# Mixing the modes on two diagonal quarters of the array, with the weights loaded ahead and a product per pair of mirrored modes

**Profiler page.** How to read it: one execution, slowest core, us unless ns; L and a number is a source line. 1 busy time by engine, 2 the same in 40 slices (tenths; PEclk the granted TensorE clock), 3 DMA queues, 4 the chain that set the end, 5 groups by cost and what they waited for, 6 DMA issues and landing times.

```text
span 2379.4 us, 61113 instructions
## 1 busy us (share of the span) xinstructions
PE 2216.2 (93%) x21212; PEld 1625.6 (68%) x21212; DVE 1805.4 (76%) x2714; ACT 1984.9 (83%) x3700; POOL 1612.6 (68%) x916
## 2 busy tenths in 40 slices
PE   5999999999992587999999999999999999999998
PEld 4777777777782575666666666666666666666665
DVE  4888888888867155887887887886787787787777
ACT  5888888888863326999999989988989989989988
POOL 4766666676643025777777777777777777777776
PEclk9999999999996787999999999999999999999999
DMA  7777777777736421666666665666666666666666
GB/s 206 203 200 205 200 198 207 198 201 197 207 95 138 100 56 54 186 182 182 186 178 193 180 187 170 192 178 183 190 178 184 188 178 182 190 177 189 190 189 186
DMA packets 808889, 421.41 MB, mean 177 GB/s; under 512 B 20912, under 2 KB 807344, under 8 KB 807472
## 3 DMA queue, kind: packets, MB, share of 16 engines
q1 hardware_dynamic: 808624, 417.86, 61.9%
HBM read 283.56 MB, written 134.22 MB: 176 GB/s over the span
## 4 chain that ended last, share of the span: by engine, by line
PE 42%; DMA 10%; SPq 4%; issue 3%; ACT 3%; DVE 1%; ACTq 0%; POOLq 0%; POOL 0%; DVEq 0%
PE g_ps L1009 30%; DMA out<-xbuf 9%; PE y_ps L1001 7%; PE v_ps L989 5%; SPq L188 2%; SPq L916 1%; PE v_ps L977 1%; ACT gx L1077 1%; DMA xbuf<-x 1%; DVE g_ps L1169 1%; ACT g_ps L1090 1%; ACT g_ps L1083 1%; ACT p_hi L1064 0%; DVE xbuf L1163 0%; ACT v_sb L1070 0%
## 5 line engine op out<-in xcount | busy, mean ns | idle before, releaser
L1009 PE MATMUL g_ps<-p_hi,stencil 128*128 128x512 f32 x2048 | 852.2, 416 | 6.3 <-DVE xbuf L1192 3.7
L950 POOL TENSOR_TENSOR p_lo<-pairs,p_hi 128x1032 fp32r<-128x1032 f32 x256 | 617.1, 2411 | 309.2 <-ACT p_hi L1064 309.2
L1009 PE MATMUL g_ps<-p_lo,stencil 128*128 128x512 f32 x2048 | 818.1, 399 | 0.0
L1009 PEld LDWEIGHTS g_ps<-p_hi,stencil 128*128 128x128 f32 x2048 | 387.1, 189 | 284.1 <-POOL p_lo L950 135.5
L945 POOL TENSOR_TENSOR pairs<-xbuf 128x1032 f32<-128x1032 f32 x256 | 488.3, 1907 | 53.1 <-POOL p_lo L950 30.3
L1192 DVE SCALAR_TENSOR_TENSOR xbuf<-xbuf,rows,g_ps 128x256 f32<-128x256 f32 x1024 | 434.1, 477 | 87.1 <-ACT g_ps L1090 70.3
L1169 DVE TENSOR_TENSOR g_ps<-gx,g_ps 128x512 f32<-128x512 f32 x512 | 348.4, 695 | 171.2 <-ACT g_ps L1083 164.6
L290 POOL TENSOR_TENSOR m_lo<-xbuf,m_hi 128x512 fp32r<-128x512 f32 x256 | 305.7, 1194 | 225.2 <-ACT m_hi L400 224.0
L1009 PEld LDWEIGHTS g_ps<-p_lo,stencil 128*128 128x128 f32 x2048 | 387.7, 189 | 81.6
L1090 ACT ACTIVATE g_ps<-g_ps,rows 128x256 f32<-128x256 f32 x1024 | 406.0, 446 | 41.8 <-DVE g_ps L1169 25.5
L481 DVE TENSOR_REDUCE rows<-square 128x1024 f32 (+1 forms) x256 | 311.1, 1215 | 116.1 <-ACT square L432 116.1
(11 more groups left out here) (120 smaller groups left out, 2412.6 us busy)
## 6 DMA issues: line engine op xcount, KB each, us to landing
xbuf<-x SPq DMA_DIRECT2D x256, 512.0 KB, 5.2
xbuf<-x SPq DMA_DIRECT2D x512, 256.0 KB, 3.2
out<-xbuf SPq DMA_DIRECT2D x512, 256.0 KB, 3.5
xbuf<-weights SPq DMA_DIRECT2D x8, 800.0 KB, 11.4
wmix<-weights SPq DMA_DIRECT2D x8, 800.0 KB, 13.9
second_sb<-second SPq DMA_DIRECT2D x1, 1230.0 KB, 8.4
mats_sb<-mats SPq DMA_DIRECT2D x1, 704.0 KB, 6.6
first_sb<-first SPq DMA_DIRECT2D x1, 32.0 KB, 5.6
```

The lines of the kernel that those rows point to most:

```text
L950: nc.gpsimd.tensor_tensor(p_lo[:, r % 2, :, 0:W + 1], pairs[:, r % 2, :, 0:W + 1], p_hi[:, r % 2, :, 0:W + 1].bitcast(FP32), ALU.subtract) ...
L1009: mm = nc.tensor.matmul(g_ps[h][:, axis], stencil[:, m, :], p[:, r % 2, 4 * h:4 * h + 4, o:o + W], start=n == 0, stop=n == len(todo) - 1)
```

**Timings so far.**

- median of 3 runs: 2379.87 us (2378.97 to 2386.64)
- the profiled execution's own time: 2381.43 us
- its span in the profile: 2379.4 us
- PE busy: 2216.2 us (93%)
- ACT busy: 1984.9 us (83%)
- DVE busy: 1805.4 us (76%)
- POOL busy: 1612.6 us (68%)
- moved by DMA: 421.41 MB, mean 177 GB/s

**Reference program.**

```python
def _gn(v, G=32, eps=1e-5):            # 64 channels: a group is two neighbouring channels
    ...
    return ((g - m) / jnp.sqrt(s + eps)).reshape(v.shape)

def compl_mul2d(x1, x2):               # _neg_freq: index a -> -a modulo 20, on both axes
    x1n, x2n = _neg_freq(x1), _neg_freq(x2)
    t1 = jnp.einsum('bixy,ioxy->boxy', x1, x2 + x2n)
    t2 = jnp.einsum('bixy,ioxy->boxy', x1n, x2 - x2n)
    return 0.5 * (t1 + t2)
...
x_ht = dht_2d(x)                                    # normalised 2-D Hartley transform
out_modes = compl_mul2d(x_ht[:, :, :20, :20], weights1)
out_ht = zeros(B, Cout, H, W).at[:, :, :20, :20].set(out_modes)
return idht_2d(out_ht)
...
# x is (32, 64, 128, 128) float32, weights (64, 64, 20, 20) float32
x = x + spectral_layer(_gn(x), weights)
x = x + depthwise_sobel_magnitude(_gn(x))
```

**Change tried.** All 64 output channels' weights stand in the lower and again in the upper partitions, as they lie in memory; `mix`'s loads are moved into pass 1's block, into buffers that pass 1 has finished with. A product has 64 rows and 64 columns; the lower partitions (planes of even batch entries) use one quarter of the array, the upper ones the quarter diagonal to it, in turn. A pair of mirrored modes has two products for each quarter, into the same place of PSUM. Also: the sums and differences are formed for half of the modes, the statistics' matmuls of 15 of the 16 tiles are issued within the tile loop, those of the last behind the second axis, the broadcast is made per group of two channels, and `coef` is cleared only where it stays zero.

```diff
-WIDE = 4
+WIDE = 8
+GPL = 2
...
+            bufs = pass1_buffers(sb, ctx)        # freed before wmix is laid over them
+            wmix = sb(mixing, "wmix", [128, C, MM])
...
 def pass1 ... sync:
+            def weights(n):
+                o = slice(n * WCH, (n + 1) * WCH)
+                for q in range(2):
+                    sp.dma_start(wmix[C * q:C * (q + 1), o], w_i[:, o, :]).then_inc(w_in[n], 16)
+
+            weights(0)
+            sp.wait_ge(pe_second, TILES + 1)
+            weights(4)
+            sp.wait_ge(summed, TILES * HALVES + 2)
+            sp.wait_ge(fold_done, TILES * CHUNKS)
+            sp.wait_ge(pe_mirror, TILES * HALVES + 2)
+            weights(1)
+            weights(2)
+            sp.wait_ge(tile_done, TILES)
+            weights(3)
+            sp.wait_ge(pe_second, TILES + 2)
+            for n in range(5, PIECES):
+                weights(n)
...
 def pass1 ... tensor:
+                    if k == 5 and not is_first(i):
+                        stats(i - 1)
...
-            for t in range(TILES):
-                if t == TILES - 1:
-                    pe.wait_ge(tile_done, TILES)
-                for a in range(2):
-                    mm = nc.tensor.matmul(t_ps[0][:, a, t:t + 1], rows[:, a, t, :], mat("ones")[:, 0:1],
-                                          start=True, stop=True, skip_group_check=True)
-            mm.then_inc(stats_pe, 1)
             for k in range(CHUNKS - 1):
                 second_axis(TILES - 1, 1, k)
+            stats(TILES - 1)
...
 def mix ... tensor:
+                x = operands(*groups[n][j])[part, 1 - s:3 - s]
+                return nc.tensor.matmul(mix_ps[n % BANKS][part, j], wmix[part, :, a * MODES + b], x,
+                                        start=s == 0, stop=s == 1, skip_group_check=True)
...
-            for c in range(2):
-                pe.wait_ge(w_low_in, (c + 1) * NW * 16)
-                pe.wait_ge(w_flipped, (c + 1) * NW)
...
-                        mm = nc.tensor.matmul(mix_ps[n % 4][OHALF * c:OHALF * (c + 1), m, :],
-                                              wmix[:, :, k], xmix[:].rearrange("p t q m -> p (t q) m")[:, :, k],
-                                              start=True, stop=True)
+            for n in range(PIECES):
+                pe.wait_ge(w_in[n], 32)
+            for n in range(GROUPS + 1):
+                ...
+                for even, odd in itertools.zip_longest(items(n), items(n - 1)):
+                    if even:
+                        run(n, 0, even)
+                    if odd:
+                        mm = run(n - 1, 1, odd)
...
 def mix ... scalar:
-            for n in range(NW):
-                mirror_weights(n)
+            act.wait_ge(differences, 1)
+            nc.scalar.activation(near[:, 2]..., near[:, 0]..., ACT.Copy, scale=-1.0).then_inc(parted_act, 1)
...
 def mix ... vector:
-            part(V, 0, 0)
-            part(V, 0, 1)
-            part(V, 1, 1).then_inc(parted_dve, 1)
+            for v, op in ((0, ALU.subtract), (1, ALU.add)):
+                for c, m in halves()[:2]:
+                    last = V.tensor_tensor(near[:, v, :, cut, c[1]], ..., ..., op)   # rows 1 to 8
+                last.then_inc((differences, parted_dve)[v], 1)
...
-                V.tensor_tensor(diag[:, n % 2], mat("ident").unsqueeze(1).to_broadcast([128, WIDE, 128]), ...
+                V.tensor_tensor(diag[:, n % 2], mat("ident")[:, 0:128:GPL].unsqueeze(1).to_broadcast(shape), ...
...
 def pass2 ... vector:
-            V.memset(coef[:], 0.0).then_inc(coef_zero, 1)
-            dve.wait_ge(coef_zero, 1)
+            for js, ks in (...six strips...):
+                V.memset(coef[:, js, :, ks], 0.0)
```

More of the change, by code:

```diff
@@ L18 @@
+import itertools
 from contextlib import ExitStack
@@ L159, in build @@
         x_in = [sem(f"p2_x_in{s}") for s in range(XSTEPS)]
+        w_in = [sem(f"w_in{n}") for n in range(PIECES)]
         def mat(name):
@@ L167, in build, with group_rows @@
             small = sb(mixing, "small", [128, 20, TILES])
-            pass1(nc, sb, ps, sem, mat, x_p, mats, first, xbuf, modes, rows, late, small,
+            with ExitStack() as ctx:
+                bufs = pass1_buffers(sb, ctx)
+            wmix = sb(mixing, "wmix", [128, C, MM])
+            pass1(nc, ps, sem, mat, x_p, w_i, mats, first, xbuf, modes, rows, late, small, bufs, wmix, w_in,
                   mats_d, first_d, second_d)
-            mix(nc, sb, ps, sem, mat, w_i, x_p, xbuf, xpad, modes, rows, late, small, mean1, corner, mscale, x_in)
-        pass2(nc, sb, ps, sem, mat, x_p, out_p, mats, xpad, modes, rows, corner, mscale, x_in)
+            mix(nc, sb, ps, sem, mat, x_p, x_all, xpad, modes, rows, late, small, wmix, w_in, mean1, corner, mscale,
+                x_in)
+        pass2(nc, sb, ps, sem, mat, x_p, out_p, mats, xpad, modes, group_rows(rows), corner, mscale, x_in)
+def group_rows(rows):
+    return rows[:].rearrange("p a t n -> p (a t n)")[:, 0:2 * PLANES // GPL].rearrange("p (a n) -> p a n", a=2)
 def x_of(xpad, r):
@@ L188, in load_step, with pass1_buffers, pass1 @@
         eng.dma_start(x_of(xpad, r)[:, 4 * q:4 * q + 4, :], x_p[:, planes_of(t, r, q), :]).then_inc(sem, 16)
-def pass1(nc, sb, ps, sem, mat, x_p, mats, first, xbuf, modes, rows, late, small, mats_d, first_d, second_d):
+def pass1_buffers(sb, ctx):
+    bufs = {"free": sb(ctx, "free", [128, WCH * MM])}
+    bufs["square"] = sb(ctx, "square", [128, 2, HALF, W])
+    bufs["prod"] = sb(ctx, "prod", [128, 2, CHUNK, 64])
+    bufs["x_hi"] = sb(ctx, "m_hi", [128, 2, HALF, RIGHT], FP32R)
+    bufs["x_lo"] = sb(ctx, "m_lo", [128, 2, HALF, RIGHT], FP32R)
+    bufs["flips"] = sb(ctx, "flips", [128, 2, 128], FP32R)
+    bufs["folded"] = sb(ctx, "folded", [128, 2, CHUNK, 32])
+    bufs["edge"] = sb(ctx, "edge", [128, 2, TILE, 2, 2])
+    bufs["edge_prod"] = sb(ctx, "edge_prod", [128, TILE, 2, 2])
+    bufs["edge_sum"] = sb(ctx, "edge_sum", [128, TILE])
+    bufs["tmodes"] = sb(ctx, "tmodes", [128, 2, NB, TILE])
+    bufs["second"] = sb(ctx, "second_sb", [128, NB, 3 * MODES])
+    return bufs
+def pass1(nc, ps, sem, mat, x_p, w_i, mats, first, xbuf, modes, rows, late, small, bufs, wmix, w_in,
+          mats_d, first_d, second_d):
     ctx = ExitStack()
     with ctx:
[L195 to L207, removed]
+        square, prod, x_hi, x_lo, flips, folded, edge, edge_prod, edge_sum, tmodes, second = (
+            bufs[n] for n in ("square", "prod", "x_hi", "x_lo", "flips", "folded", "edge", "edge_prod", "edge_sum",
+                              "tmodes", "second"))
         t_ps = [ps(ctx, f"t_ps{g}", [128, HALF, PITCH]) for g in range(2)]
@@ L342, in edges, with stats @@
                 mm.then_inc(pe_edge, 1)
+            def stats(i):
+                pe.wait_ge(tile_done, i + 1)
+                for a in range(2):
+                    mm = nc.tensor.matmul(stat_ps[:, a, i:i + 1], rows[:, a, i, :], mat("ones")[:, 0:1],
+                                          start=True, stop=True, skip_group_check=True)
+                mm.then_inc(stats_pe, 1)
             def first_axis(i, k, g):
@@ L498, in _, with halves, mix @@
             edges(TILES - 1, 1)
-            dve.wait_ge(stats_pe, 1)
+            dve.wait_ge(stats_pe, TILES)
             for a, name in enumerate(("diffs", "s2")):
[L501 to L513, removed]
+                nc.vector.tensor_copy(small[:, SMALL.index(name), :], stat_ps[:, a])
+def halves():
+    n, h = MODES, MODES // 2
+    return [((slice(1, h), slice(0, 1)), (slice(n - 1, h, -1), slice(0, 1))),
+            ((slice(1, h), slice(1, n)), (slice(n - 1, h, -1), slice(n - 1, 0, -1))),
+            ((slice(0, h + 1, h), slice(1, h)), (slice(0, h + 1, h), slice(n - 1, h, -1)))]
+def mix(nc, sb, ps, sem, mat, x_p, x_all, xpad, modes, rows, late, small, wmix, w_in, mean1, corner, mscale, x_in):
     ctx = ExitStack()
     with ctx:
-        xmix = sb(ctx, "xmix", [128, TILES, 2, MM])
-        wmix = sb(ctx, "wmix", [128, OHALF, MM])
-        partial = sb(ctx, "partial", [128, 2, BATCHES, TILES])
+        H = MODES // 2
+        NEAR = 8
+        BANKS = 4
+        partial = sb(ctx, "partial", [128, 2, 8, TILES])
         pair_ps = ps(ctx, "pair_ps", [128, 2, TILES])
-        mix_ps = [ps(ctx, f"mix_ps{g}", [128, MGRP, B]) for g in range(4)]
-        wide_ps = [ps(ctx, f"wide_ps{g}", [128, WIDE, 128]) for g in range(2)]
+        mix_ps = [ps(ctx, f"mix_ps{g}", [128, 16, 2, TILES]) for g in range(BANKS)]
+        wide_ps = [ps(ctx, f"wide_ps{g}", [128, WIDE, TILE // GPL]) for g in range(2)]
         chain = sem("m_chain")
@@ L558, in mixed_pieces @@
[L558 to L585, removed]
+        spare = rows[:].rearrange("p a t n -> p (a t n)")
+        near = x_all[:, 0:3 * TILES * NEAR * MODES].rearrange("p (v t a b) -> p v t a b", v=3, t=TILES, b=MODES)
@@ new lines, in mix @@
+        row9 = spare[:, 0:960].rearrange("p (v t b) -> p v t b", v=3, t=TILES)
```

(177 more changed lines are left out.)

59 lines of the change are left out of this document (16 added, 43 removed).

**Predicted.** The prediction took no engine to be full where the change acts, only a sequence of single waits. Its terms, 25 + 39 + 8 + 7 + 4 - 2 = 81 us saved, gave 2299 us, range 2280 to 2330.

**After the run.** The kernel now needs 1.3% less time.

The changed kernel takes 2347.03 us (median of 4 runs, 2346.26 to 2348.56), the kernel before 2379.42 us beside it (4 runs, 2369.26 to 2386.64). The ratio is 0.987 with a 95% interval of 0.9843 to 0.9896: faster, by 32 us (1.3%), where 81 had been forecast. The profiled spans are 2345.1 and 2379.4 us, 34.3 us apart.

A forecast was written before the change was run, and what follows sets the result against it.

The forecast's parts named there:

- the term of 39 us for faster products: At the products: overlapping quarters take 27 to 36 ns for each of 1600 records, about 39 us less than 91.8 us.
- the term of 9 us behind the products: Behind the products: 7 us from fewer broadcast matmuls and 4 from smaller clearing of `coef`, minus 2 for larger last batches.
- The forecast's rival: At the products: strided 64-column loads limit, quarters do not overlap, 110 ns a record, 176 us, about 2424 us; slower 0.03.
- Its other case: At the products: no overlap but the old 57 ns a record, still faster, about 2338 us; no separate chance given.
- The start of the products: Before the products: all 13.1 MB of weights must be in, so they start near 749 us, 8 us earlier.
- the term of 25.4 us for the stop in the middle: Within the products: the wait for the second half of the weights goes, saving 25.4 us.
- 7 us from fewer broadcast matmuls: Behind the products: half as many broadcast matmuls save about 7 of some 15 us.
- 4 from the smaller clearing of `coef`: Behind the products: clearing less of `coef` saves 4 us.
- 2 lost to larger last batches: Behind the products: the larger last batches of the sums cost 2 us.

**Why the prediction was half right, and where the other half went.**

The forecast was 2299 us; measured were 2347.03 us. Direction and most waits were right. The step that failed is the term of 39 us for faster products; the term of 9 us behind the products came to 3.6.

**The products did not get faster, and this is the main cause of the miss: each weight load now takes 64 strided columns instead of 32, and that holds a record at 55 ns at either clock.** A record is a weight load with its matmul; the 800 products are 1600 of them. The forecast took 27 to 36 ns a record, from pass 1's 36, and expected 39 us less. The products took 94.8 us against 91.8 before, 55 ns a record in turns against 57. Two effects of size two cancel:

| weight columns, all with a stride of 400 elements | one part of the array alone | two parts in turn |
|---|---|---|
| 32 | 57 ns (kernel before), 56 (trial with 32, and 16 moving columns) | 28 ns (the same trial) |
| 64 | 107 ns | 55 ns |

The quarters do overlap, as forecast: in turn they take half the time of one alone. But going from 128 rows by 32 columns to 64 by 64 doubled the columns to load. Halving the moving columns left the record at its length (2347.04 us for the kernel), halving the weight columns as well brought it from 55 to 28 ns and the kernel to 2303.05 us. The 3.0 us more come from the first and last groups, which have no partner.

**Why pass 1 misled.** Its 36 ns a record also hold 64 weight columns, but those lie side by side in memory, and its clock is 1.0. Here the 64 weights are every 400th element, and the clock is 0.50. Either one by itself holds a record, in turns, at 53 to 55 ns. Strided weights with all 128 rows took the same time at clock 1.0 as at 0.50 (185 and 184 records in 10 us); packed weights on the quarters, where the clock stayed at 0.50, took 53 ns; packed weights with 128 rows took 53 ns too before the clock rose, and 29 ns at 1.0, and the kernel 2308.38 us, 43 less than the same one with strided weights. The forecast's rival had named strided weights as the limit, at 110 ns a record, which is right for one quarter alone (107 ns); but it had tied this to quarters that do not overlap, and they do, so the products took 94.8 us and not 176. Its other case, about 2338 us with no overlap and the old 57 ns, is the nearest to the measured time, by luck: there is an overlap, and the doubled columns use it up.

The Trainium skill, page "TensorE: Matmul & The Clock Gate", section "LDWEIGHTS (loading the stationary operand)", gives the load as columns over 1.2, in ns. For 64 columns that is an estimate of 53 ns. The trace is near it for records in turns, 55 ns with strided weights at either clock and 53 with packed ones at the low clock. It differs for a quarter alone, where a record, its load included, takes 107 ns (57 with 32 columns), and for packed weights at the high clock, where it takes 29; the measurement decides. The Trainium skill, page "SBUF — State Buffer", section "Door 1: The DMA port swizzle (why `[64,N]` ≈ `[32,N]`)", says that each access that crosses into a new 16-byte line pays a penalty. The step here is 1600 bytes, and the pair of runs above, packed and not, agrees with it at the high clock.

**The clock.** Before the change it rose from 0.50 to 1.0 some 4 us into the products, which did not make them faster (57 ns at both levels). After the change it stayed at 0.50 for all 95 us, and when dense matmuls had brought it to 1.0 beforehand, it fell back some 3 us into the products, while one quarter still worked alone at over 100 ns a record, and the kernel took 2346.6 us, the same. With 128 rows instead of 64 in each product it rose again, and fell and rose further on. So the low clock costs nothing as long as the weights are strided; with packed ones it is what is left (the products took 91.7 us on the quarters at 0.50, and 57.7 us with 128 rows, with most of them at 1.0). No run shows the quarters in turns at 1.0.

**The start of the products.** The forecast put it 8 us earlier, since all 13.1 MB of weights must be in; it came 10.1 us earlier, and TensorE sat idle for 40 us until the last piece landed. This step held, and so did the term of 25.4 us for the stop in the middle, which is gone.

**Behind the products.** Forecast: 7 us from fewer broadcast matmuls, 4 from the smaller clearing of `coef`, 2 lost to larger last batches, 9 in all. These three parts hold: from the last product to the pair sums 10.9 us against 8.4, and from there to the first coefficient operation 9.3 us against 19.5. Missing was a new collision. Once VectorE no longer spends 4.4 us on clearing, its coefficient operations fall into GpSimd's clearing of `coef_t`, 5.3 us, which before the change had ended just ahead of them (at 901.5 us, they began at 902.1); two of them took 2.43 and 2.78 us in place of 0.43 and 0.41, and the transposes came 6.3 us behind the first coefficient instead of 2.2. With GpSimd's clearing put behind them they took 0.38 and 0.41 us again. That gave back 4.1 us, as much as the smaller clearing had brought; 3.6 us were left. The Trainium skill, page "SBUF — State Buffer", section "Who interferes with whom", says that VectorE in its two-port modes and GpSimd share a pair of ports, which one holds for a whole instruction while the other is blocked. This trace agrees in that GpSimd's two clearings began first and VectorE's two long operations each ended 0.2 us behind one of them; it does not show the mode of an operation.

**What to carry to other kernels.**

For matmuls with as few moving columns as here (16 or 32), count the weight columns of each and look at how they lie in memory before counting rows, quarters or moving columns: a split of the array that doubles the columns can give back what the overlap brings. When a rate is borrowed from another stage of the kernel, check that operand layout and granted clock are the same there. And when an operation on one engine is cut, see what of another engine now runs beside its successors.

**What the runs showed of the hardware that was not expected.**

- With strided weights the record's length did not depend on the clock: 10 us hold 184 records at 0.50 and 185 at 1.0 (128 rows). With packed weights it was shorter at the high clock: 53 ns at 0.50 and 29 ns at 1.0 within one run with 128 rows, and 53 ns at 0.50 on the quarters.
- Turns on two column halves overlap as well as turns on two diagonal quarters: 55 ns both, against 107 ns alone. The Trainium skill, page "TensorE: Matmul & The Clock Gate", section "The mechanism", says that a weight load overlaps with matmuls in flight only when the row group differs. The run with the same 128 rows in all products shows records that overlap without that; which of their parts do, it does not show.
- 95 us of products on quarters, without a gap in TensorE's busy time, did not bring the clock up and did not hold it once it was up; products with 128 rows and the same columns brought it up at times. Why the rows matter stays open.
